# First edge pass of a four-layer graph network: kept rows spread over all chunks instead of two whole chunks in eight

**Trace summary.** One profiled execution on the slowest core, in us unless ns is written; L12 is line 12 of the kernel. 1 busy time (PEld: TensorE's weight loads), 2 busy tenths in 40 slices (PEclk: granted clock), 3 DMA queues, 4 the chain that ended last, 5 costly groups with the idle time before them and its releaser, 6 DMA issues. The chain is left out here.

```text
span 10555.8 us, 256075 instructions
## 1 busy us (share of the span) xinstructions
PE 7991.0 (76%) x88983; PEld 7100.2 (67%) x88983; DVE 6240.8 (59%) x17891; ACT 3471.9 (33%) x6439; POOL 4303.7 (41%) x3929
## 2 busy tenths in 40 slices
PE   5665666766776999999868887888875777777777
PEld 5443566666666988898757776777754677666676
DVE  4996233333335999999856665566653544544544
ACT  1000122222223666666534443344431222222221
POOL 2887656565610000000023342244323666666663
PEclk9766777777766999999969897788875776777766
DMA  5312222222213223223222221222211111111111
GB/s 66 45 38 48 52 55 55 56 56 55 57 27 83 93 93 94 94 90 92 74 65 77 75 79 56 71 76 76 76 54 23 22 22 22 22 22 22 22 22 24
DMA packets 639193, 594.58 MB, mean 56 GB/s; under 512 B 384326, under 2 KB 488102, under 8 KB 638568
## 3 DMA queue, kind: packets, MB, share of 16 engines
q1 hardware_dynamic: 511192, 436.31, 15.1%
q0 software_dynamic: 125776, 150.49, 7.7%
q10 hardware_dynamic: 1728, 0.25, 0.0%
HBM read 536.45 MB, written 50.23 MB: 56 GB/s over the span
## 5 line engine op out<-in xcount | busy, mean ns | idle before, releaser
L792 POOL DMA_INDIRECT soft_G<-soft,soft_idx x1568 | 1540.4, 982 | 908.1 <-issue 406.8
L792 POOL DMA_INDIRECT msg_G<-msg_src,msg_idx x1176 | 1184.0, 1007 | 779.0 <-issue 325.8
L1755 POOL DMA_INDIRECT sage_chunk_rows<-sage_rows,chunk_src x672 | 842.2, 1253 | 1492.5 <-PE ps L1790 1170.4
L1799 ACT ACTIVATE sage_G<-ps 128x384 bf16<-128x384 f32 (+1 forms) x2100 | 990.6, 485 | 1271.9 <-PE ps L1810 1084.8
L1822 PE MATMUL ps<-sage_G,sage_ohd 128*128 128x192 bf16 x8232 | 1106.9, 260 | 357.1 <-issue 217.8
L1728 DVE TENSOR_SCALAR sage_ohd<-iota,sage_cols 128x256 bf16<-128x256 bf16 x4116 | 941.7, 283 | 725.0 <-PE ps L1822 639.6
L1810 PE MATMUL ps<-T,sage_ohT 128*128 128x192 bf16 x8232 | 1118.4, 261 | 27.9 <-issue 25.6
L662 POOL MEMSET acc<- 96x1280 f32 x30 | 34.4, 1162 | 2604.8 <-POOLq L2148 2288.9
L1602 PE MATMUL ps<-att_far,att_ohT 128*128 128x65 bf16 x15582 | 930.4, 195 | 155.2 <-DVE att_ohT L1541 101.3
L1822 PEld LDWEIGHTS ps<-sage_G,sage_ohd 128*128 128x128 bf16 x8232 | 744.3, 103 | 439.8 <-issue 252.2
L1602 PE MATMUL ps<-acc,att_ohT 128*128 128x65 bf16 x15582 | 929.8, 195 | 17.4 <-issue 17.4
(11 more groups left out here) (459 smaller groups left out, 16987.3 us busy)
## 6 DMA issues: line engine op xcount, KB each, us to landing
sage_rows<-srow SPq DMA_DIRECT2D x336, 320.0 KB
acc<-pair_rows SPq DMA_DIRECT2D x196, 448.0 KB, 3.7
att_rows<-pair_rows SPq DMA_DIRECT2D x147, 448.0 KB
msg_edge<-edge_attr SPq DMA_DIRECT2D x196, 256.0 KB
soft_G<-soft,soft_idx POOLq DMA_INDIRECT x1568
sage_rows<-srow SPq DMA_DIRECT2D x84, 288.0 KB
msg_G<-msg_src,msg_idx POOLq DMA_INDIRECT x1176
kept_rows<-acc POOLq DMA_DIRECT2D x49, 256.0 KB
```

The source lines that it names most:

```text
L792: eng.indirect_dma_start(B["G"][h][:, j, :], None, src_table, bass.IndirectOffsetOnAxis(ap=B["idx"][h][:, j:j + 1], axis=0)).then_inc(gath ...
L1755: pool.indirect_dma_start(chunk_rows[n % 2][:, j, :], None, sage_rows, bass.IndirectOffsetOnAxis(ap=chunk_src[:, n, j:j + 1], axis=0)).the ...
L1799: act.activation(G[s % RING][:, 0:m, :], ps[:, s % RING, 0:m * 3 * D].rearrange("p (c n) -> p c n", c=m), ACT.Copy).then_inc(S["taken"], 1)
```

**Starting point.**

| | us |
|---|---|
| time, median of 3 runs (lowest, highest) | 10546.47 (10538.37, 10551.42) |
| span of the profiled execution | 10555.8 |
| POOL from the first to the last gather of the message pass | 1034.0 to 2989.6 |
| POOL from the first to the last gather of the soft pass | 8042.1 to 10424.6 |
| busy over the span: PE, DVE, ACT, POOL | 7991.0, 6240.8, 3471.9, 4303.7 |

**Reference program.**

```python
source_x = jnp.take(node_x, sources, axis=0)
target_x = jnp.take(node_x, targets, axis=0)
message_in = jnp.concatenate((source_x, target_x, edge_x), axis=1)
message_x = _mlp(message_in, msg_W1, msg_b1, msg_W2, msg_b2)
agg = jax.ops.segment_sum(message_x, targets, num_segments=num_nodes)
...
edge_index = jnp.stack([src, dst])
h = jnp.maximum(_layernorm(x, axis=-1), 0.0)
x = x + _L0_gnn_ref(h, edge_attr_64, src, dst, L0_gnn_msg_W1, ...)
```

**Modification.**

`KEPT` becomes a count. Of every chunk's eight row tiles the last two are kept rows; the first six are gathered by POOL in the pass, in three pairs, each behind a wait on one step of PE. The semaphores, the waits of DVE on rows and the closing counts follow from it.

```diff
-KEPT = (2, 6)
+KEPT = 2
...
-        kept_chunks = [c for c in range(C - 1) if c % U in KEPT]
-        kept_rows = dram("kept_rows", (len(kept_chunks), P, TPC * D))
+        QUADS = C * KEPT // TPC
+        kept_rows = dram("kept_rows", (C, P, KEPT * D))
...
                     def wait_gather(eng, h, turn):
-                        if h in kept:
+                        if kept:
                             eng.wait_ge(kept_in[h], turn * 16)
-                        else:
-                            eng.wait_ge(gathered[h], turn * (16 * TPC))
+                        eng.wait_ge(gathered[h], turn * (16 * FETCHED))
...
                     def gather(eng, c, h, turn):
-                        if h in kept:
-                            return
                         eng.wait_ge(S[rows_user], at(c, U))
                         eng.wait_ge(S["idx"], at(c))
                         hold(eng)
-                        for j in range(TPC):
-                            if j and j % 2 == 0:
-                                user, back = paces[j // 2 - 1]
+                        for j in range(FETCHED):
+                            if j % 2 == 0 and paces[j // 2]:
+                                user, back = paces[j // 2]
...
                                 def load_kept(c, h, turn, last):
-                                    if h in kept:
-                                        sp.wait_ge(S[rows_user], at(c, U))
-                                        hold(sp)
-                                        q = (turn + -1) * len(kept) + kept.index(h)
-                                        sp.dma_start(B["G"][h][:].rearrange("p j d -> p (j d)"), kept_rows[bass.ds(q, 1)].rearrange("o p n -> p (o n)")).then_inc(kept_in[h], 16)
-
-                                chunks(sp, (0, load_kept), (2, body))
+                                    sp.wait_ge(S[rows_user], at(c, U))
+                                    hold(sp)
+                                    sp.dma_start(B["G"][h][:, FETCHED:TPC, :].rearrange("p j d -> p (j d)"), kept_rows[bass.ds(c, 1)].rearrange("o p n -> p (o n)")).then_inc(kept_in[h], 16)
+
+                                chunks(sp, *([(0, load_kept)] if kept else []), (2, body))
...
-            pool.dma_start(kept_rows[q], kept_G[q % KRING].rearrange("p j d -> p (j d)")).then_inc(stored[q % KRING], 16)
+            per = TPC // KEPT
+            pool.dma_start(kept_rows[q * per:(q + 1) * per].rearrange("c p n -> p c n"), kept_G[q % KRING].rearrange("p (c j) d -> p c (j d)", j=KEPT)).then_inc(stored[q % KRING], 16)
...
-                for j in range(TPC):
-                    pool.indirect_dma_start(kept_G[q % KRING][:, j, :], None, msg_src, bass.IndirectOffsetOnAxis(
-                        ap=srci[:, kept_chunks[q], j:j + 1], axis=0)).then_inc(gathered[q % KRING], 16)
+                for t in range(TPC):
+                    c, j = q * (TPC // KEPT) + t // KEPT, TPC - KEPT + t % KEPT
+                    pool.indirect_dma_start(kept_G[q % KRING][:, t, :], None, msg_src, bass.IndirectOffsetOnAxis(
+                        ap=srci[:, c, j:j + 1], axis=0)).then_inc(gathered[q % KRING], 16)
...
-                  rows_user="msg", win_user="em", win_table=soft_dst, wcols=1, paces=(("spread", U - 2), ("oh_turned", U - 4), ("sums", U - 1)))
+                  rows_user="msg", win_user="em", win_table=soft_dst, wcols=1, paces=(None, ("spread", U - 2), ("oh_turned", U - 4), ("sums", U - 1)))
```

More of the change, by code:

```diff
@@ L60, in gnn_kernel @@
     TWICE = C * CE - E
-    assert C % 2 == 0 and HALF <= P and TWICE % TPC == 0 and TAIL and E >= CE and (C - 1) * CE < E
+    assert C % 2 == 0 and C * KEPT % TPC == 0 and HALF <= P and TWICE % TPC == 0 and TAIL and E >= CE and (C - 1) * CE < E
     DUP = TWICE // TPC
@@ L707, in edge_pass @@
         def edge_pass(name, stages, src_table, cols, bufs, programs, rows_user, oh_user="sums", win_user="pre",
-                      last_stage="acc", win_table=None, wcols=0, edges=False, oht=F32, kept=(), paces=()):
+                      last_stage="acc", win_table=None, wcols=0, edges=False, oht=F32, kept=0, paces=()):
             with ExitStack() as scope:
@@ L715, in edge_pass @@
                 loaded = [scope.enter_context(nc.semaphore(f"{name}_loaded{k}")) for k in range(2)]
-                kept_in = {h: scope.enter_context(nc.semaphore(f"{name}_kept{h}")) for h in kept}
+                kept_in = [scope.enter_context(nc.semaphore(f"{name}_kept{h}")) for h in range(U if kept else 0)]
+                FETCHED = TPC - kept
                 def buf(n, shape, dt=F32, k=2):
@@ L845, in _ @@
                         def _(eng):
-                            landed = [(k not in kept) * (C // U + (k < C % U)) * (16 * TPC) for k in range(U)]
+                            landed = [(C // U + (k < C % U)) * (16 * FETCHED) for k in range(U)]
                             for s, n in zip(gathered, landed):
-                                if n:
-                                    eng.wait_ge(s, n)
+                                eng.wait_ge(s, n)
                             eng.inc_swdge_sem(gathered, landed, mode="sub")
@@ L853, in _ @@
                         def _(sp):
-                            for s in [*S.values(), *loaded, *kept_in.values(), s_held]:
+                            for s in [*S.values(), *loaded, *kept_in, s_held]:
                                 sp.sem_clear(s)
@@ L1115, in finish_kept @@
         def finish_kept(pool):
-            for q in range(len(kept_chunks) - 3, len(kept_chunks)):
+            for q in range(QUADS - 3, QUADS):
                 store_kept(pool, q)
-            count = [len(range(k, len(kept_chunks), KRING)) for k in range(KRING)]
+            count = [len(range(k, QUADS, KRING)) for k in range(KRING)]
             for k in range(KRING):
@@ L1311, in _ @@
                             clear_beside(pool)
-                            gather_kept(pool, EARLY[1] + 4, len(kept_chunks))
+                            gather_kept(pool, EARLY[1] + 4, QUADS)
                             finish_kept(pool)
```

**Predicted.** It took a loop as the bound: long gather bursts on POOL slow PE, whose late-seen steps then stop POOL. Pauses -97 and stores +29 made -68 us on 10546.5, about 10480 us; range 10,380 to 10,600, the forecast's own 10,425 to 10,525.

**After the run.** The edit saved 0.88% of the run time.

| | before | after |
|---|---|---|
| time, median | 10542.42 us (10520.12 to 10551.42, 4 runs) | 10450.48 us (10431.12 to 10465.96, 4 runs) |
| ratio, 95% interval | | 0.9912 [0.9897, 0.9926] |
| profiled execution, span | 10555.8 us | 10429.3 us |
| POOL's account of the message pass: gathers busy + idle | 1184.0 + 779.0 = 1963.0 us | 1216.7 + 628.4 = 1845.1 us |

The changed kernel is 0.9% faster, 92 us by the medians (the median of before has one run more than that of three runs above). The profiled execution of after (10431.12 us) is the shortest of its four, so the two spans (126.5 us apart) show more than the medians do. The pass itself is 118 us shorter by POOL's account.

The account below looks back on a forecast made before the run.

Parts of the forecast that it names:

- The forecast case: Whole kernel: fewer long pauses of POOL, slightly dearer stores, about 10,480 us; chance 0.53.
- The long waits lose their cause: POOL in the message pass: without skipped chunks, the 46 long waits on the index copy lose their cause.
- 160 pauses of 2.19 us, 350 us: POOL in the message pass: as many pauses as before, all short, 350 us against 447, so -97 us.
- the step that takes the number to be the same: Message pass: PE's work per gather over eight chunks is unchanged, so POOL's pauses stay at 160.
- Gathers' busy time, 0: POOL in the message pass: 1,176 gathers stay busy 1184.0 us, a change of 0.
- one of the prediction's own signs of being wrong: POOL in the pass: busy time rising because gathers meet one-hots more often would show the prediction wrong.
- the same number of one-hot operations meets the same number of gathers: Message pass: reason given for leaving the gathers' mean of 1,007 ns, collisions included, unchanged.
- Stores, +29 us: POOL in `slots`, ahead of the pass: 49 stores in shorter runs cost +0.6 us each, all on the path.
- SP's extra loads and DVE's second wait, 0: SP's 147 more load issues and DVE's added wait for kept rows are covered: 0; SP's uncovered 49 us.
- The sum: Whole kernel: -97 + 29 = -68 us against the median of 10546.5, about 10480 us.
- The rival "slower", from 196 pauses on: Message pass: POOL stops at every other wait, 294 pauses, +183 us with stores, 10,730 us; chance 0.15.
- "Much faster", 98 pauses: Message pass: short bursts hardly slow PE, a pause every second chunk, -183 us with stores, 10,363 us; chance 0.15.

Follow-up runs that it names:

- e3: Kernel before, whole chunks still kept, but its three waits moved ahead of tiles 0, 2 and 4 of a gathered chunk; ratio to before 0.9971.
- e1: Changed kernel without the three waits ahead of the pairs of gathers; ratio to before 1.0041.
- e2: Changed kernel with only the first of its three waits a chunk, ahead of tile 0; ratio to before 1.0005.
- e8: Changed kernel without the first wait, ahead of tile 0, the other two kept; ratio to before 0.9893.
- e7: Kernel before, unedited, profiled once more on another chip; POOL's account of the pass 1966.7 us.
- e0: Changed kernel, unedited, run and profiled again; ratio to before 0.9897, POOL's account of the pass 1873.2 us.
- e11: Changed kernel, unedited, run and profiled a third time on another chip; ratio to before 0.9886, POOL's account 1872.1 us.
- e6: Changed kernel with VectorE's one-hot of the first edge pass computed for one of eight tiles; ratio to before 0.991 (one run).
- e4: Changed kernel with each store of kept rows written as one 2 KB run a partition; ratio to before 0.9903.

**Why the prediction was right, and where its steps were off.**

The forecast case came in: 10,480 us was forecast, -0.6%, and -0.9% was measured, with both the sign and the mechanism. That the time is as near as 30 us is in part luck, since errors of both signs cancel in the sum below. Its steps one by one:

- *The long waits lose their cause.* Right. They were 222.6 us in 47 and are 7.0 in 4. e3 shows that it is the spread that does it, and e1, e2 and e8 that it needs the waits ahead of tiles 2 and 4, but not the one ahead of tile 0.
- *160 pauses of 2.19 us, 350 us.* Right in kind, mis-sized. By the same account, idle less usual gaps less the first start, after has 628.4 - 317.6 - 6.1 = 305 us, so the term was forecast at -97 and measured at -142. On the other chips it was -115 (e7 to e0) and -126 (e7 to e11). The 160 counts every wait in the list, short ones too; by gaps over 0.9 us there were 142 pauses before and 143 after (154 in e7, 156 and 146 in e0 and e11), so the step that takes the number to be the same held. The mean of such a pause was near the price taken (2.09, 2.12 and 2.20 us). So 160 of 2.19 was too many at about the right price.
- *Gathers' busy time, 0.* Wrong by +32.7 us, and +26.0 from e7 to e0; a rise of the busy time was one of the prediction's own signs of being wrong. The step failed in "the same number of one-hot operations meets the same number of gathers". In before's trace 110 gathers take over 1.15 us, in after's 141, and every one of them starts while a one-hot runs. What they take beyond 0.945 us rises from 71.9 to 104.6 us, which is the whole of the 32.7. On the timeline above the one-hot runs when the second gather behind each of two pauses starts. Over all, the long ones grew among the first gathers of a burst (9 to 34) and from the third on (35 to 60), not among the second (66 to 47). e6 shows that this was no loss of its own: with the collisions gone, waits take their place. The account's terms add up to the pass, but they aren't independent of each other.
- *Stores, +29 us.* Mis-sized: +0.218 us each, not +0.6, so +10.7 us. That is about a third of the value taken. The Trainium skill ("DMA: Bandwidth & Descriptors", on where the 2 us goes), which the prediction weighed here, leaned the right way: four times the runs cost 37% more. Nothing of it can be seen in the whole time (e4).
- *SP's extra loads and DVE's second wait, 0.* Right. No wait on a kept row appears among POOL's or DVE's in the pass after, and by the semaphores' times the 151 waits of DVE's L927 ended on TensorE's `pre` (135) or `sums` (16).
- *The sum.* -97 + 29 = -68 against -118 in the pass and +11 ahead of it, -107. The pauses were put 45 us too dear, the stores 18, and 8 us of usual gaps were left out; the collisions go 33 us the other way: 45 + 18 + 8 - 33 = 38, about the difference. The medians moved by 92 us, the profiles by 126.5, and what lies outside these terms is not accounted for. The forecast's own range, 10,425 to 10,525, is narrower than the ends named for it give together: 131 pauses with stores at 0 come to 10,395 us, 175 pauses with stores at +60 to 10,538.
- *The rival "slower", from 196 pauses on.* Its price per pause was the weak point. e2 has 125 pauses, fewer than before or after, and gains nothing, because each is 3.72 us. e6 has 201 and isn't longer than the changed kernel. The count alone doesn't decide.
- *"Much faster", 98 pauses.* It didn't come: by gaps over 0.9 us a burst has 8.2 gathers on average before and after (1,176 gathers, 142 and 143 pauses). The reason given against it, that TensorE that is hardly slowed lets POOL run on until the burst is long, fits the burst of 12 above, but no run isolates it.

**To carry to other kernels.**

Where one engine's bursts starve another, as here, split the work so that no stretch is skipped: a chunk that asks nothing of the bursting engine lets it run ahead, and it pays at the next stop, whichever wait that is. Keep the waits that cut the bursts, since without them (e1) the kernel was 1.5% slower than with them. And check whether a term of an account is free before counting on it: 110 us of shorter gathers bought nothing here.

**What was not expected of the hardware.**

- TensorE under gathers: some 85 matmuls in the first 6 to 9 us of a burst, then some 1 to 4 a us, until 1.4 to 1.8 us after the last gather of the two long bursts shown. Without gathers it is 12.2 a us at a granted clock of 1.00, with 112 GB/s of other DMA traffic at the same time.
- TensorE's semaphore `pre` was raised more than 2 us after the start of its last matmul in 117 of 196 chunks with gathers, and 0.21 us after it in all 196 without.
- A store from POOL of the same 256 KB kept POOL busy for 0.804 us in 512 runs of 512 bytes and for 0.586 us in 128 runs of 2 KB: 0.57 ns for each further run.
- The gathers' mean of 1,035 ns held 91 ns of collisions with the one-hot: with seven eighths of that operation gone, it was 944 ns.
